# The column order of projected q and k, and the rows of the stack that a q piece fills

**Profiler page.** The page is one execution under the profiler, slowest core; times in us unless marked ns, Lnnn a source line. Parts: engine busy times, 40 slices in busy tenths (PEclk is TensorE's granted clock), DMA queues, the critical chain, the costliest instruction groups (busy, mean ns, idle before and its releaser), DMA issues. The chain is left out here.

```text
span 1996.3 us, 41195 instructions
## 1 busy us (share of the span) xinstructions
PE 1440.7 (72%) x15112; PEld 986.1 (49%) x15285; DVE 1278.7 (64%) x3068; ACT 810.5 (41%) x1170; POOL 723.3 (36%) x635
## 2 busy tenths in 40 slices
PE   3998368776738454688889889888447667753997
PEld 2666134444427343466666556565324444432665
DVE  5887246656647532678778778787426566663775
ACT  1332235544411111455555556555226445531331
POOL 4678202222424110234454444544400233223565
PEclk9999679888975556899999999999868778775998
DMA  1222464665425304213123033030055755542231
GB/s 42 59 79 64 89 93 105 117 114 118 100 83 163 95 6 87 38 38 44 33 55 44 27 51 54 12 44 12 28 95 105 108 137 117 92 84 77 85 89 59
DMA packets 204946, 146.70 MB, mean 73 GB/s; under 512 B 18724, under 2 KB 177667, under 8 KB 204772
## 3 DMA queue, kind: packets, MB, share of 16 engines
q1 hardware_dynamic: 204260, 143.43, 34.1%
q0 software_dynamic: 512, 0.85, 0.2%
HBM read 70.51 MB, written 26.74 MB: 49 GB/s over the span
## 5 line engine op out<-in xcount | busy, mean ns | idle before, releaser
L1922 POOL TENSOR_TENSOR l_attn_p_lo<-l_attn_prob,l_attn_p_hi 64x1024 f16<-64x1024 f32 x64 | 184.6, 2884 | 384.3 <-ACT l_attn_p_hi L2020 384.3
L535 DVE TRANSPOSE_TENSOR_REDUCE l_xattn_mt<-l_xattn_score 128x32 f32<-128x1024 f32 x128 | 159.2, 1244 | 168.2 <-PE l_xattn_score L683 166.7
L491 ACT ACTIVATE l_xattn_prob<-l_xattn_score 128x1024 f32<-128x1024 f32 x128 | 130.9, 1023 | 250.8 <-PE l_xattn_score L698 250.8
L427 POOL TENSOR_SCALAR l_xattn_var_eps<-l_xattn_mv 128x8 f32<-128x8 f32 x16 | 8.3, 520 | 415.7 <-DVE l_xattn_mv L581 415.7
L2011 ACT ACTIVATE l_attn_prob<-l_attn_score 128x1024 f32<-128x1024 f32 x64 | 65.5, 1023 | 169.2 <-PE l_attn_score L2238 169.2
L2205 PE MATMUL l_attn_bank<-l_attn_wv,l_attn_xT 128*128 128x512 f32 x256 | 132.1, 598 | 1.7 <-issue 1.2
L2254 PE MATMUL l_attn_score<-l_attn_v_hi,l_attn_p_hi 128*128 128x65 f16 x896 | 90.2, 196 | 58.2 <-issue 47.3
L2276 PE MATMUL l_attn_extra<-l_attn_wo,l_attn_oT 128*128 128x128 f32 x1024 | 129.4, 279 | 3.3 <-ACT l_attn_oT L2001 2.5
L2020 ACT ACTIVATE l_attn_p_hi<-l_attn_score 64x1024 f16<-64x1024 f32 x128 | 130.3, 1018 | 1.6
L2276 PEld LDWEIGHTS l_attn_extra<-l_attn_wo,l_attn_oT 128*128 128x128 f32 x1024 | 120.4, 192 | 19.1 <-issue 15.7
L683 PE MATMUL l_xattn_score<-q_st,k_st 128*64 128x256 f16 x1024 | 97.0, 321 | 45.1 <-DMA k_st<-l_xattn_k_lo 29.1
(11 more groups left out here) (354 smaller groups left out, 3841.8 us busy)
## 6 DMA issues: line engine op xcount, KB each, us to landing
l_xattn_x<-after_l_attn SPq DMA_DIRECT2D x16, 512.0 KB
l_xattn_c<-in_ctx_dram SPq DMA_DIRECT2D x16, 512.0 KB, 12.0
q_st<-l_xattn_q_hi SPq DMA_DIRECT2D x128, 64.0 KB
k_st<-l_xattn_k_hi SPq DMA_DIRECT2D x32, 256.0 KB, 7.6
l_xattn_x_res<-after_l_attn SPq DMA_DIRECT2D x16, 512.0 KB, 4.0
l_xattn_num<-l_xattn_av SPq DMA_DIRECT2D x32, 256.0 KB, 3.3
l_xattn_rec<-l_xattn_recs SPq DMA_DIRECT2D x64, 128.0 KB
after_l_xattn<-l_xattn_y SPq DMA_DIRECT2D x16, 512.0 KB, 8.2
```

The source lines that it names most:

```text
L491: nc.scalar.activation(prob[:, t2, :], score[t2][:, :, :].rearrange("p a c -> p (a c)"), ACT.Exp)\
L535: nc.vector.tensor_reduce(mt[:, :], score[t2][:, :, :].rearrange("p a (c q) -> p (a c) q", q=32), AX.X, ALU.max, apply_transpose=True).the ...
L1922: nc.gpsimd.tensor_tensor(p_lo[64:128, t2, :, 1, :], prob[64:128, t2, :, :], p_hi[64:128, t2, :, 1, :], ALU.subtract).then_inc(p_lo1_ok, 1)
```

**Timings so far.**

| | before |
|---|---|
| time, median of 3 (lowest, highest) | 2010.17 us (2002.83, 2025.02) |
| profiled execution: its time, its span | 1998.02 us, 1996.3 us |
| mean granted TensorE clock | 0.853 of full speed |
| busy PE, PEld, DVE, ACT, POOL | 72%, 49%, 64%, 41%, 36% |
| q1, the hardware queue: packets, MB, share of 16 engines | 204260, 143.43, 34.1% |
| scores matmul of cross attention (L683) | 1024 times, 97.0 us |

**Task.**

```python
qw = q @ Wq + bq
kw = k @ Wk + bk
vw = v @ Wv + bv
qh = qw.reshape(B, Tq, H, HD)          # H = 16, HD = 8
kh = kw.reshape(B, Tk, H, HD)
vh = vw.reshape(B, Tk, H, HD)
logits = jnp.einsum('bqhd,bkhd->bhqk', qh, kh) * scale
logits = jnp.where(causal, logits, -jnp.inf)     # first layer only
attn = jax.nn.softmax(logits, axis=-1)
out = jnp.einsum('bhqk,bkhd->bqhd', attn, vh).reshape(B, Tq, D)
return out @ Wo + bo
```

**Modification.** A projected feature is 32f + 8h + d in the weights. The columns of the projected q went in order (h, d, f) and now go in order (d, f, h); those of k went in order (h, d, f) and now go in order (d, h, f). So row 4d + h of a stack part holds feature d of slot h, where it was row 8h + d. A q piece, which filled 8 adjacent rows of the stack from 32 adjacent rows of q, now fills 8 rows four apart from 32 rows four apart over all 128. A k piece is placed as before. Sizes and numbers of all copies are the same, and the score matmuls are untouched.

```diff
+Q_FROM, Q_ORDER = "k (f h d) -> k d f h", "k (d f h) -> k d f h"
+K_FROM, K_ORDER = "k (f h d) -> k d h f", "k (d h f) -> k d h f"
...
-                perm = "k (f h d) -> k h d f"
-                nc.vector.tensor_scalar(wq_p[:, :].rearrange("k (h d f) -> k h d f", h=4, f=4),
-                                        wq[:, :].rearrange(perm, h=4, f=4), scale, None, ALU.mult).then_inc(w_ready, 1)
-                nc.vector.tensor_copy(wk_p[:, :].rearrange("k (h d f) -> k h d f", h=4, f=4),
-                                      wk[:, :].rearrange(perm, h=4, f=4)).then_inc(w_ready, 1)
+                nc.vector.tensor_scalar(wq_p[:, :].rearrange(Q_ORDER, h=4, f=4),
+                                        wq[:, :].rearrange(Q_FROM, h=4, f=4), scale, None, ALU.mult).then_inc(w_ready, 1)
+                nc.vector.tensor_copy(wk_p[:, :].rearrange(K_ORDER, h=4, f=4),
+                                      wk[:, :].rearrange(K_FROM, h=4, f=4)).then_inc(w_ready, 1)
...
                 for h4 in range(4):
                     for part, src in enumerate(PARTS[0]):
-                        r = 32 * part + 8 * h4
-                        sp.dma_start(q_st[r:r + 8, u, :, h4, :], src[32 * h4:32 * h4 + 32, :])\
-                          .then_inc(q_placed[u], DMA)
+                        own = slice(32 * part + h4, 32 * part + 32, 4)
+                        sp.dma_start(q_st[own, u, :, h4, :], src[h4:P:4, :]).then_inc(q_placed[u], DMA)
```

More of the change, by code:

```diff
@@ L290, in _ @@
                 scale = float(HD) ** -0.5
-                perm = "k (f h d) -> k h d f"
-                nc.vector.tensor_scalar(wq_p[:, :].rearrange("k (h d f) -> k h d f", h=4, f=4),
-                                        wq[:, :].rearrange(perm, h=4, f=4), scale, None, ALU.mult).then_inc(w_ready, 1)
-                nc.vector.tensor_copy(wk_p[:, :].rearrange("k (h d f) -> k h d f", h=4, f=4),
-                                      wk[:, :].rearrange(perm, h=4, f=4)).then_inc(w_ready, 1)
-                for n, f in ((0, scale), (1, 1.0)):
-                    nc.vector.tensor_scalar(rows_p[0:1, n, :].rearrange("k (h d f) -> k h d f", h=4, f=4),
-                                            rows[0:1, n, :].rearrange(perm, h=4, f=4), f, None, ALU.mult)\
+                nc.vector.tensor_scalar(wq_p[:, :].rearrange(Q_ORDER, h=4, f=4),
+                                        wq[:, :].rearrange(Q_FROM, h=4, f=4), scale, None, ALU.mult).then_inc(w_ready, 1)
+                nc.vector.tensor_copy(wk_p[:, :].rearrange(K_ORDER, h=4, f=4),
+                                      wk[:, :].rearrange(K_FROM, h=4, f=4)).then_inc(w_ready, 1)
+                for n, f, order, source in ((0, scale, Q_ORDER, Q_FROM), (1, 1.0, K_ORDER, K_FROM)):
+                    nc.vector.tensor_scalar(rows_p[0:1, n, :].rearrange(order, h=4, f=4),
+                                            rows[0:1, n, :].rearrange(source, h=4, f=4), f, None, ALU.mult)\
                       .then_inc(w_ready, 1)
@@ L1809, in _ @@
                     nc.vector.memset(neg_half[:, :], -0.5).then_inc(cleared, 1)
-                    perm = "k (f h d) -> k h d f"
                     dve.wait_ge(w_loaded, 10 * DMA)
                     scale = float(LATENT) ** -0.5
[L1813 to L1816, removed]
+                    nc.vector.tensor_scalar(wq_p[:, :].rearrange(Q_ORDER, h=4, f=4),
+                                            wq[:, :].rearrange(Q_FROM, h=4, f=4), scale, None, ALU.mult).then_inc(b_ready, 1)
+                    nc.vector.tensor_scalar(rows_p[0:1, 0, :].rearrange(Q_ORDER, h=4, f=4),
+                                            rows[0:1, 0, :].rearrange(Q_FROM, h=4, f=4), scale, None, ALU.mult)\
                       .then_inc(b_ready, 1)
@@ L1830, in _ @@
                     dve.wait_ge(w_cols, 2)
[L1831 to L1834, removed]
+                    nc.vector.tensor_copy(wk_p[:, :].rearrange(K_ORDER, h=4, f=4),
+                                          score[0][:, 0, 0:P].rearrange(K_FROM, h=4, f=4)).then_inc(b_ready, 1)
+                    nc.vector.tensor_copy(rows_p[0:1, 1, :].rearrange(K_ORDER, h=4, f=4),
+                                          score[0][0:1, 1, 0:P].rearrange(K_FROM, h=4, f=4)).then_inc(b_ready, 1)
                     nc.vector.tensor_copy(bo_all[:, :], score[1][:, 0, 0:P]).then_inc(b_ready, 1)
@@ L1879, in place @@
                         for part, src in enumerate(PARTS[0]):
-                            r = 32 * part + 8 * h4
-                            sp.dma_start(q_st[r:r + 8, u, :, h4, :], src[32 * h4:32 * h4 + 32, :]).then_inc(placed[u], DMA)
+                            own = slice(32 * part + h4, 32 * part + 32, 4)
+                            sp.dma_start(q_st[own, u, :, h4, :], src[h4:P:4, :]).then_inc(placed[u], DMA)
             def load_residual(n, i, u):
```

**Outcome.** The kernel now needs 4.0% less time.

The changed kernel takes 1933.6 us (1930.42 to 1934.78, 4 runs) against 2013.45 us before (2002.83 to 2025.02, 4 runs, which include the three given above): a ratio of 0.960, 95% interval 0.954 to 0.966. Its profiled execution took 1933.29 us, that of before 1998.02 us.

What follows compares the result with a forecast made beforehand. The prediction took the shared DMA queue, with slow q pieces ahead of k, to set each cross-attention group's start. It counted 49 us for 14 later groups, with small clock and next-wait effects: 2010 - 52 = 1958 us, range 1915 to 2006 us.

Steps and rivals of the forecast that it cites:

- the queue sets the start of a group: Cross-attention stages: scores wait for q and k placements in one shared queue, q ahead of k; PE idled 4.92 us.
- the rate of adjacent rows is poor and spread rows reach the rate of issue: Q placements: eight adjacent stack rows take writes at 66 GB/s; rows four apart, read and written, reach some 94 GB/s.
- a placement shortens by 3.5 us: Q placement of 786 KB in the cross stages: 11.9 us at 66 GB/s becomes 8.4 us, so 3.5 us less.
- each of the 14 later groups of the two cross stages gains as much: Cross stages: 3.5 us for each of 14 later groups, within 64 us of waits to be had.
- the forecast of 49 us: Cross stages: gain of 14 later groups at 3.5 us each, the main term of the sum.
- in the latent stage PE waits for no placement: Latent stage: PE waits for no placement there, so nothing was counted.
- The rate of issue was also taken as fixed: SyncE issue of q pieces: 64 KB per 0.7 us, some 94 GB/s, used for the new layout's placement time.
- a few microseconds would be lost to the next wait: After the shortened placements: a few us of the gain may be lost to the next wait.
- a few come back from the clock: Granted clock, half speed around the gap before a group's scores: a few more us may come back.
- The way to the other side: Strided rows no better or worse, or denser q delays later loads: 14 groups lose 1.5 us each, 2031 us; slower 0.05.

**Why the prediction was right, and where its sum was small.**

The main cause: the twelve q copies that stand ahead of k in the one queue were held back by writing to eight adjacent rows of the stack, and PE's scores of a group wait for k. With only the written rows spread (rows four apart, read rows as before) the kernel took 1940.67 us against 2009.02 us of the kernel before beside it, ratio 0.968; with only the read rows spread it took 2014.78 us. The whole change took 1933.6 us against 2013.45 us.

- That the queue sets the start of a group, through k standing behind q: right. Two quite different edits that shorten the q copies' time in the queue gave nearly the same total. Leaving four of twelve q copies out of the kernel before, with its adjacent rows, started the first scores 17.1 us after the first q copy and took 1934.76 us; the change starts them after 17.2 us and takes 1933.6 us. Before it was 23.2 us.
- That the rate of adjacent rows is poor and spread rows reach the rate of issue: right in the numbers. At the first placement of the first cross stage the q copies went at 58 to 68 GB/s at a DMA share of 0.51 to 0.58 before, and at 98 to 106 GB/s at 0.32 to 0.34 after. The forecast had drawn this from a stretch of the trace with 207 GB/s at a share of 0.69, in which a load ran beside a row-strided copy, and so it was a guess which of the two was fast; it had also put the read rows down beside the written ones. The two runs above part them, and only the written ones count. By the port map of the Trainium skill, page "SBUF — State Buffer", section "Door 1: The DMA port swizzle", groups of four rows share a port, so eight adjacent rows reach two ports and, by its 27.2 GB/s per port, an estimated 54 GB/s; eight rows two or four apart reach four or eight ports, an estimated 109 or 218 GB/s. The traces agree in the order and not in the size: 58 to 69 GB/s for adjacent written rows, all above the estimate, and the rate of issue for both spreads. They bear out a limit by written rows without showing the ports themselves.
- That a placement shortens by 3.5 us, and that each of the 14 later groups of the two cross stages gains as much: the total of this term came out, the step did not. The delay from the first q copy to the scores shortened by 6.0 us at the first placement, and by 6.5 us (22.63 to 16.15) in a later group of the second cross stage, nearly twice 3.5. But only part of that reaches the time of a later group. Between the first q copies of groups two to eight the first cross stage went from 240.8 to 220.2 us and the second from 240.4 to 216.0 us; with what the two stages gained behind that, 1.3 and 5.7 us, it is 52 us for 14 groups, 3.7 us each. That the forecast of 49 us is so near is in part luck, as the shortening was taken too small and what is hidden behind other work was left out. Part of the missing shortening is the backlog: between 245 and 247 us, after all copies of the placement were issued, the queue of before moved 66 GB/s with all engines busy and that of the change 127 GB/s. The rest was not taken apart.
- The term that was missing is the first placement of each of the three stages, where nothing hides it; the forecast counted later groups alone. It said that in the latent stage PE waits for no placement, and that was a misreading: PE waited 18.2 us there for the last k copy of the first group, and 12.5 us after the change. In the two cross stages this wait went from 17.4 to 11.1 us and from 17.1 to 11.0 us. The three stages gained 4.9, 3.6 and 6.5 us by it up to their second group, 15 us in all; the steady groups of the latent stage gained nothing, as forecast. With the 52 us above that is 67 us; 2.3 us were lost in the last experts and elsewhere, and the spans of the two profiled executions differ by 64.7 us. The forecast had 52 in all. The other 15 us of the measured 80 are the distance of the profiled execution of before, 1998.02 us, from its median of 2013.45 us.
- The rate of issue was also taken as fixed, and it was not: a q copy is issued in 606 ns and no longer 666 ns, 0.7 us for twelve. That is the 0.7 us between the written rows alone and the whole change, 17.9 and 17.2 us to the first scores. Whether it shortens the kernel is not shown: the medians are 1940.67 and 1933.6 us, but the four executions of the former spread from 1931.54 to 1947.19 us and reach into the range of the latter. By itself, with adjacent written rows, the shorter issue gained nothing (ratio 1.0033, 1.0005 to 1.0062), as k then waits behind a longer backlog.
- That a few microseconds would be lost to the next wait, and a few come back from the clock: the mean granted clock of the two cross stages rose from 0.85 to 0.88 and from 0.76 to 0.82. How many microseconds that is was not taken apart. The next wait shows when still more is taken from the queue: with four q copies less on top of the change, 2.6 us come off the first placement, but only 15 us off the whole kernel, about 1 us for each of its 16 cross groups.
- The way to the other side, that denser q copies delay the loads behind them, did not come: issue of a context load to landing has a median of 9.2 us where it was 12.0.

The order of the copies counts too. With the two loops of the placement swapped and adjacent rows kept, so that four copies in a row write to blocks eight rows apart in one part of the stack, the q copies went at 80 GB/s instead of 68, the first scores came 2.1 us sooner after the first q copy (the change: 6.0), and the profiled execution was 24 us shorter than that of before (the change: 65). Both times are a little over a third of what the change gives. The medians, 1972.2 against 2009.02 us, give about half, since the profiled execution of before was one of its faster ones. What stays open is why the order raises the rate. By the port map of the Trainium skill, page "SBUF — State Buffer", section "Door 1: The DMA port swizzle", rows 64 apart and rows eight apart lie on different ports and rows 32 apart on the same, so the order of the copies would change which ports are busy at once; no run here isolates that.

**What to carry to other kernels.**

A copy within the on-chip memory has a rate that depends on which rows it writes: when the DMA share is high and the GB/s are low (here 0.54 of the engines for 66 GB/s), divide the one by the other for a few stretches, and suspect the written rows where the rate per busy engine differs twofold. Then change the written rows alone, for the profile by itself does not tell them from the read ones. If the layout is yours to choose, permute weight columns so that a copy's rows lie apart; two apart was already enough here. Look also at what stands behind such copies in the same queue, for the gain is in what waits for the last of them. Count the first group of each stage apart: nothing hides its placement (PE waited 17 to 18 us for it here), while later groups hide a part.

**What the runs showed of the hardware beyond expectation.**

- Issue of a 64 KB copy on SyncE takes 666 ns when it reads 32 adjacent rows and 606 ns when it reads 32 rows four apart, whichever rows it writes (latent stage: 672 and 611 ns).
- Rows read four apart over all 128 are no faster than 32 adjacent ones: 69 and 68 GB/s, with adjacent written rows. With written rows four apart, reading 32 adjacent rows moved 90 / (16 x 0.24) = 23 GB/s per busy engine, and reading 32 rows four apart 106 / (16 x 0.34) = 19 GB/s.
- With q's backlog gone, k and the loads behind it still keep every engine busy at a modest rate, here of the changed kernel, before the loads alone go faster:

```profile
247.00:249.00 2.00, 0.00 (x0) 0.00 (x0) 0.00 (x0) 0.00 (x0) 0.00 (x0) 0.50 1.07 121
...
251.00:253.00 2.00, 1.30 (x9) 0.54 (x8) 0.65 (x1) 0.00 (x0) 0.00 (x0) 0.50 1.17 279
```

- The kernel before varies between executions from 2002.83 to 2025.02 us, the changed one from 1930.42 to 1934.78 us. Beside the other runs the kernel before took 1982.56 to 2020.69 us.
